# One operand built on VectorE instead of GpSimd, and six fill matmuls left out

### Which function is being tuned?

```
q, k, v = layernorm(x), ctx, ctx
ig, fg = gates(q, k, v);  cs = cumsum(log_sigmoid(fg))
log_D  = cs[s] - cs[t] + ig[t]   for t <= s, else -inf
D      = exp(log_D - max_t log_D)
C      = (q k^T / sqrt(64)) * D                          # per head
h      = C / (max(|sum C|, exp(-max)) + 1e-6) @ v
x      = x + layernorm(h) * ln_scale
u      = layernorm(x)
x      = x + u + 0.5 * (silu((layernorm(u) * gamma + beta) @ w1 + b1) @ w2 + b2)
```

### What was edited?

VectorE makes rside for all chunks, at the tick at which GpSimd made it for chunks 2 to 7 (78 ticks ahead of the chunk's end tick). The shape, the buffers and the values are the same. The six fills in front of the first gate matmuls of the queries are left out. Nothing else is changed.

```diff
 WARM = {
     ...
-    ("q_norm", 0): 5, ("decay", 1): 3, ("G_q", 0): 6,
+    ("q_norm", 0): 5, ("decay", 1): 3,
 }
 ...
                 if c >= PAIR:
                     normalise(pool, c)
-                c = due("rside", t)
-                if c >= PAIR:
-                    if more(pool, "g_base", c // PAIR + 1):
-                        pool.wait_ge(s_["g_base"], c // PAIR + 1)
-                    if more(pool, "arg_psum", c - 1):
-                        pool.wait_ge(s_["arg_psum"], c - 1)
-                    heads_of_base(pool, c)
 ...
                     dve.drain().then_inc(s_["g_base"], 1)
                 c = due("rside", t)
-                if 0 <= c < PAIR:
-                    dve.wait_ge(s_["g_base"], 1)
+                if c >= 0:
+                    if more(dve, "g_base", c // PAIR + 1):
+                        dve.wait_ge(s_["g_base"], c // PAIR + 1)
                     if more(dve, "arg_psum", c - 1):
                         dve.wait_ge(s_["arg_psum"], c - 1)
                     heads_of_base(dve, c)
```

### What did one profiled run look like?

The page is one execution under the profiler, slowest core; times in us unless marked ns, Lnnn a source line. Parts: engine busy times, 40 slices in busy tenths (PEclk is TensorE's granted clock), DMA queues, the critical chain, the costliest instruction groups (busy, mean ns, idle before and its releaser), DMA issues.

```text
span 282.5 us, 4917 instructions; the slowest of 8 cores (279.4 to 282.5 us)
## 1 busy us (share of the span) xinstructions
PE 264.4 (94%) x1759; PEld 220.9 (78%) x1759; DVE 199.6 (71%) x481; ACT 172.4 (61%) x286; POOL 124.8 (44%) x146
## 2 busy tenths in 40 slices
PE   6997899899999997799998997999999999999994
PEld 5775777688887876588887786788898888888883
DVE  4648888998878779766794959658949746664631
ACT  1436348859987369596558479674585674636340
POOL 7310223650999962475517603534518333231330
PEclk9999979999999999799999999999999999999999
DMA  5999994400010000000052000000020000100001
GB/s 147 272 317 278 307 316 140 114 2 1 0 29 10 2 0 0 3 0 2 0 130 96 0 1 2 0 2 0 37 77 1 0 2 0 54 24 0 0 3 74
DMA packets 15390, 17.27 MB, mean 61 GB/s; under 512 B 884, under 2 KB 11252, under 8 KB 15366
## 3 DMA queue, kind: packets, MB, share of 16 engines
q1 hardware_dynamic: 15078, 16.65, 20.0%
q10 hardware_dynamic: 288, 0.31, 0.3%
HBM read 14.86 MB, written 2.10 MB: 60 GB/s over the span
## 4 chain that ended last, share of the span: by engine, by line
PE 65%; DVE 15%; issue 9%; ACT 4%; DVEq 3%; POOL 3%; POOLq 0%; ACTq 0%
PE ZZ L999 20%; PE YY L975 16%; PE SA L1173 5%; DVE ybuf L682 5%; PE SC L946 4%; PE ZZ L1074 3%; PE SC L1008 3%; PE SC L1016 3%; PE SC L1125 2%; PE SC L1151 2%; DVE nrms L834 1%; DVE g_r L711 1%; PE SA L1136 1%; DVE hx L826 1%; POOL ylo L417 1%
## 5 line engine op out<-in xcount | busy, mean ns | idle before, releaser
L682 DVE SCALAR_TENSOR_TENSOR ybuf<-YY,ccol,ybuf 128x256 f32<-128x256 f32 x192 | 83.6, 476 | 30.2 <-PE YY L975 26.4
L975 PE MATMUL YY<-hhi,w 128*128 128x256 f32 x256 | 69.5, 294 | 8.4 <-DVE ybuf L682 7.3
L417 POOL TENSOR_TENSOR ylo<-yfull,yhi 128x512 fp32r<-128x512 f32 x32 | 41.4, 1293 | 65.2 <-ACT yhi L531 65.1
L975 PE MATMUL YY<-hlo,w 128*128 128x256 f32 x256 | 66.1, 281 | 0.0
L516 ACT ACTIVATE ybuf<-YY,ccol 128x256 f32<-128x256 f32 x64 | 32.7, 563 | 49.6 <-PE YY L975 49.4
L975 PEld LDWEIGHTS YY<-hhi,w 128*128 128x128 f32 x256 | 48.4, 189 | 17.9 <-DVE ybuf L682 11.1
L999 PE MATMUL ZZ<-w2h,yhi 128*128 128x512 f32 x128 | 52.0, 407 | 0.1
L975 PEld LDWEIGHTS YY<-hlo,w 128*128 128x128 f32 x256 | 48.6, 190 | 4.2
L999 PE MATMUL ZZ<-w2h,ylo 128*128 128x512 f32 x128 | 50.8, 397 | 0.0
L999 PE MATMUL ZZ<-w2l,yhi 128*128 128x512 f32 x128 | 50.4, 393 | 0.0
L999 PEld LDWEIGHTS ZZ<-w2h,ylo 128*128 128x128 f32 x128 | 24.2, 189 | 5.6
(11 more groups left out here) (142 smaller groups left out, 439.3 us busy)
## 6 DMA issues: line engine op xcount, KB each, us to landing
w_raw<-q SPq DMA_DIRECT2D x16, 512.0 KB, 11.3
kT<-ctxT SPq DMA_DIRECT2D x4, 512.0 KB, 7.0
vaug<-ctx SPq DMA_DIRECT2D x8, 256.0 KB, 5.9
out<-xr SPq DMA_DIRECT2D x8, 256.0 KB, 2.1
xr<-x SPq DMA_DIRECT2D x7, 256.0 KB, 9.0
xr<-x ACTq DMA_DIRECT2D x1, 256.0 KB, 3.4
staged<-gate_wT SPq DMA_DIRECT2D x1, 96.0 KB
ccol<-cols ACTq DMA_DIRECT2D x1, 44.0 KB, 3.4
```

The costliest lines, as they stand in the source:

```text
L417: pool.tensor_tensor(ylo[:, u % YD, :], yfull[:, u % YD, :], yhi[:, u % YD, :].bitcast(F32), ALU.subtract).then_inc(s_["ylo_ready"], 1)
L682: last = dve.scalar_tensor_tensor(out=acc, in0=ypsum[k % 2][:, js], scalar=s1c[:, k * NJ + j:k * NJ + j + 1], in1=acc, op0=ALU.mult, op1=A ...
L975: last = pe.matmul(ypsum[k % 2][:, js], w1[:, k, j * P:(j + 1) * P], ht[:, n % 2, k, :], start=ht is hhi, stop=ht is hlo)
```

### What were the times without the change?

| what | value |
|---|---|
| median of 3 runs | 283.76 us (283.22 to 285.6) |
| the profiled execution: its time, its span | 284.37 us, 282.5 us |
| spans of the cores | 279.4 to 282.5 us |
| TensorE (PE) busy | 264.4 us, 94% of the span |
| VectorE (DVE) busy | 199.6 us, 71% |
| ScalarE (ACT) busy | 172.4 us, 61% |
| GpSimd (POOL) busy | 124.8 us, 44% |
| chain that ended last | PE 65%, DVE 15%, issue 9%, ACT 4% |
| granted clock of TensorE, cores 5 and 6 | 0.988 of full speed |
| granted clock, cores 0, 2, 3, 4 and 7 | 1.000 |

### What was predicted before the run?

TensorE was taken to bound the kernel, busy 264.4 of 282.5 us. Terms -1.6 (fills), +1.2 (chunk 6) and +0.8 (chunk 2) sum to +0.4 us; predicted 284.0 us, between 281.6 and 286.4.

### Faster or slower?

The edit cost 1.5% of the run time.

| | before | after |
|---|---|---|
| median of 4 runs | 283.96 us (283.22 to 285.6) | 288.86 us (286.42 to 289.96) |
| the profiled execution: its time, its span | 284.37, 282.5 us | 286.42, 284.6 us |
| spans of the cores in it | 279.4 to 282.5 us | 280.7 to 284.6 us |

The ratio after to before is 1.0152, with a 95% interval of 1.0098 to 1.0207: the kernel became slower by about 4 us.

What follows compares the result with a forecast made beforehand.

Steps and rivals of the forecast that it cites:

- The fills were worth 1.6 us: Ahead of the queries' first gate matmuls: leaving out six fill matmuls starts the gate chain earlier, minus 1.6 us.
- Chunk 6's build costs 1.2 us: On VectorE between the last gate operation (178.03) and the next accumulation (178.68), whose bank TensorE awaits: plus 1.2 us.
- Chunk 4's build costs nothing, having over 1 us of slack: Chunk 4's build, moved to VectorE, was said to have over 1 us of slack: nothing added.
- Chunk 2's build costs 0.8 us, at most 1.2: Among accumulations and weight scalings at 68 to 72 us, where VectorE is nearly full: plus 0.8 us, at most 1.2.
- GpSimd's relief is worth nothing: 11.3 us off GpSimd's queue credited with nothing: busy 44%, and TensorE's one wait on it ends with vaug's load.
- Chunks 5 and 7 cost nothing: Builds of chunks 3, 5 and 7 fall near VectorE's gaps or ahead of work not awaited soon: nothing.
- The sum, +0.4 us: Whole kernel: fills -1.6, chunk 6's build +1.2 and chunk 2's build +0.8 give +0.4 us.
- The clock was named only as a way to a faster kernel: Two cores at clock 0.988: if the shorter prologue spares them the lower clock, the time falls to about 281.3 us.

### Why was the prediction wrong?

The forecast was 284.0 us, between 281.6 and 286.4, most likely within 1%; measured were 288.86 us against 283.96, 1.5% slower by the ratio. (The sum of the forecast, +0.4 us on the 283.76 us known then, gives 284.2; why it says 284.0 isn't stated.)

The main cause of the outcome is that the builds for chunks 2, 4 and 6 stand in VectorE's queue ahead of operations that TensorE and ScalarE wait for. With just these three put back on GpSimd the kernel took 282.05 us, and with them on VectorE 287.37 us, measured together: 5.3 us. (Both had one more drain in VectorE's queue. It closes a gap of 0.35 us that the change had opened there, ahead of an accumulation near 112 us.) Left on VectorE but six ticks later, behind those operations, the time was 284.49 us, within 0.5% of the kernel before. So it's their place, not VectorE's load, though chunk 2's build still cost 1.5 us at the later place.

- **The fills were worth 1.6 us: right.** Without them alone the kernel took 282.36 us against 286.12, ratio 0.9895; the first feed-forward unit starts 1.0 to 2.6 us earlier, 1.8 us on average, on the six cores whose clock had not fallen by then in either profile, and the two cores at the full clock in both end 2.7 and 1.2 us earlier.
- **Chunk 6's build costs 1.2 us: right in size and place.** The way from unit 14 to unit 15 is 1.1 us longer.
- **Chunk 4's build costs nothing, having over 1 us of slack: wrong, and the largest miss of the sum.** It costs 2.1 us. The prediction named no operation for its slack. The residual's coefficients, behind the build in VectorE's queue, have none: before, ScalarE took them up 0.04 us after they were ready, and now it waits 2.11 us for them and hands the delay on to TensorE. The forget-gate operand fl had 1.4 us, and TensorE now waits 0.7 us for it. And the build took nearly twice its time from VectorE, 2.15 us instead of 1.20: it held up GpSimd's subtraction ylo (1.97 us instead of 1.29), behind which VectorE's coefficients then stood for 0.95 us (1.17 instead of 0.22).
- **Chunk 2's build costs 0.8 us, at most 1.2: wrong in size.** It costs 1.9 us on a core at the full clock: its own 1.2 us, and 0.7 us that VectorE stands behind GpSimd, as with chunk 4: fl takes 0.87 us after, 0.15 before, and ends with GpSimd's subtraction ylo (68.72 and 68.71 us on core 0).
- **GpSimd's relief is worth nothing: wrong, to the good.** The wait named for it (kg, an operand of GpSimd's that stands behind a load) indeed stayed, at 0.2 to 0.7 us on four cores. But with chunk 3's build off GpSimd, its later work no longer runs back to back (81.6 to 90.5 us on core 0) over an operation of VectorE. Before, core 0 showed this:

```profile
87.44 3.60 DVE L857 SCALAR_TENSOR_TENSOR hx<-hx,hmvs,lnsc 128x512 f32<-128x512 f32 x1
...
91.88 0.39 PE L975 MATMUL YY<-hhi,w 128*128 128x256 f32 x1 [1.38 <-DVE ybuf L682]
```

  After, that operation takes 0.74 us, TensorE's wait of 1.38 us is gone, and the way from unit 4 to unit 5 is 1.6 us shorter (7.3 us instead of 8.9). It is 7.3 us too where chunks 2, 4 and 6 are back on GpSimd, and 8.9 us where only the fills are left out. That GpSimd's run held the operation up is read from these times; no run tests it alone.
- **Chunks 5 and 7 cost nothing: right.** The units around them move by 0.2 us at most.
- **The sum, +0.4 us: wrong.** On two cores that kept the full clock both before and in the changed kernel with more fills in TensorE's waits, it is +1.2 and +1.4 us (279.8 to 281.0 and 279.4 to 280.8 us).
- **The clock was named only as a way to a faster kernel: wrong.** It went the other way. TensorE waits more behind VectorE after the change, and in the profile after every core's clock fell to 1.2 GHz between 112 and 125 us, and one core's also from 70 to 77 us, 1.6 us after a wait of 0.98 us, where no core fell in the four profiles with chunk 2's build on GpSimd. That core ended last:

```profile
60.00:68.00 8.00, 7.11 (x39) 5.92 (x37) 6.98 (x17) 6.48 (x11) 0.45 (x1) 1.00 0.00 1
70.00:74.00 4.00, 4.00 (x25) 3.54 (x24) 3.30 (x9) 3.02 (x5) 2.68 (x4) 0.50 0.00 0
```

  (Windows of core 3 after; PEclk is the third number from the end: 0.50 from 70 to 74 us.) The slowest cores of the four executions after had mean clocks of 0.970 to 0.982, where the profiled one before had 0.988 (in other executions of the kernel before it was down to 0.976). With more fills in TensorE's waits near 112 and 178 us the falls there were gone, but half of the ten executions still took 288.8 to 290.3 us, with slowest cores at 0.970 to 0.980: so the falls at these two places alone don't make the time.

So of the 4.9 us between the medians, some 1.3 us are the direct cost on every core, and the remaining 3.6 us, by difference, come on the slowest core, which had the lowest clock. That the clock makes this part is argued from the cores' clocks and not shown by a run. Short falls cost little (0.5 and 0.6 us for 3.4 us at half the clock, on two cores with only the fills left out); longer ones cost more: 2.4 us for 6.8 us at half the clock in the rows above, and 3.2 us for 13.7 us on a core of the changed kernel with the drain. A load that lands late also holds single cores up, by 0.5 to 1.8 us near 150 us, but it does so before the change too. Which fall made the slowest core slow in the runs without a trace stays open, and so does what the 0.35 us of the new gap add to the clock's part: the ratios with it and without it, 1.0152 and 1.0078, come from two measurements, and their intervals overlap. Opened in the kernel before, by two drains, the same gap cost 0.4 us on a core at the full clock and left the time as it was (ratio 0.9993).

### What carries over to other kernels?

When work moves to another engine, list what stands behind it in that queue and who waits for each of those, not only for the next one; the same build cost 2.1 us ahead of the coefficients and nothing six ticks later. Two engines that block each other pay twice: look for operations that grow when they overlap, before and after. (The Trainium skill's page "Perfetto Trace Analysis", section "Optimizing Scalar/DVE Operations", warns that shifting work between GpSimd and VectorE might not help, as they share a read port; here it helped for chunk 3 and hurt for 2, 4 and 6.) And test the parts of a change apart: half of this one was worth 1%.

### What did the hardware show?

- An operation of VectorE on 128 by 2 elements took 1.17 us instead of 0.22, and one of 32 by 8 took 0.87 instead of 0.15, each ending with GpSimd's tensor_tensor beside it.
- The same drain and wait took 0.35 us more when the instruction stood two places further on in VectorE's queue. Such a gap stood at record 187 of VectorE in both kernels and at record 315 after the change, 128 apart; with one place more it was gone. What lies behind it wasn't tried.
- Whether a core's clock falls differs between cores that run the same program: 5 of 8 fell at the same place with the fills out alone, behind the same waits of 1.84 us as in the kernel before, where 2 of 8 fell.
